# Four joints reordered in a two-layer attention and expert kernel, with products without a reader in TensorE's waits

**Profile.** One profiled execution on the slowest core, in us unless ns is written; L12 is line 12 of the kernel. 1 busy time (PEld: TensorE's weight loads), 2 busy tenths in 40 slices (PEclk: granted clock), 3 DMA queues, 4 the chain that ended last, 5 costly groups with the idle time before them and its releaser, 6 DMA issues.

```text
span 618.5 us, 13060 instructions
## 1 busy us (share of the span) xinstructions
PE 530.9 (86%) x3993; PEld 364.3 (59%) x3993; DVE 424.7 (69%) x1166; ACT 317.2 (51%) x751; POOL 130.1 (21%) x163
## 2 busy tenths in 40 slices
PE   6798777878999999999999299999998369999980
PEld 5677534454666666666666257777775246666650
DVE  3788556651776788788788268999982547754454
ACT  1465455455887554564554035666565038863220
POOL 5110000007500000000366312111110066003440
PEclk9966556577999999999999558999998569999995
DMA  8753426346744344344454882232311326411116
GB/s 227 210 187 136 154 78 181 109 137 187 182 154 141 116 140 162 110 139 161 144 188 147 150 175 75 66 75 76 110 33 31 118 80 200 157 52 44 61 63 192
DMA packets 33965, 79.59 MB, mean 129 GB/s; under 512 B 4856, under 2 KB 21696, under 8 KB 33904
## 3 DMA queue, kind: packets, MB, share of 16 engines
q1 hardware_dynamic: 29872, 67.77, 36.5%
q0 software_dynamic: 4032, 11.02, 6.1%
HBM read 62.53 MB, written 16.24 MB: 127 GB/s over the span
## 4 chain that ended last, share of the span: by engine, by line
PE 70%; DVE 14%; issue 4%; DMA 4%; ACT 4%; POOL 1%; SPq 1%; POOLq 0%; DVEq 0%; ACTq 0%
PE bank L805 26%; PE bank L828 12%; PE bank L816 4%; PE bank L954 3%; DVE region L1583 3%; PE bank L928 3%; PE bank L939 2%; DMA region<-normal_rows,gi 2%; PE bank L777 2%; PE bank L699 2%; PE bank L908 2%; PE bank L880 1%; PE bank L888 1%; DMA whi<-token_results 1%; PE bank L623 1%
## 5 line engine op out<-in xcount | busy, mean ns | idle before, releaser
L805 PE MATMUL bank<-whi,region 128*128 x504 | 172.1, 384 | 0.0
L1266 DVE SCALAR_TENSOR_TENSOR wlo<-stage,whi 128x768 f16<-128x768 f32 x96 | 91.4, 959 | 16.7 <-ACT whi L1002 16.7
L1129 ACT ACTIVATE sg<-bank 128x256 f32<-128x256 f32 x126 | 48.4, 384 | 103.4 <-PE bank L805 102.9
L805 PE MATMUL bank<-wlo,region 128*128 x252 | 96.8, 384 | 0.0
L1479 DVE SCALAR_TENSOR_TENSOR hh<-bank,sg 128x256 f32<-128x256 f32 x126 | 53.3, 423 | 58.9 <-ACT sg L1129 52.1
L553 POOL DMA_INDIRECT token_results<-region,si x42 | 48.3, 1150 | 208.6 <-DVE region L1493 207.3
L1002 ACT ACTIVATE whi<-stage 128x768 f16<-128x768 f32 x96 | 80.5, 847 | 0.0
L805 PEld LDWEIGHTS bank<-whi,region 128*128 128x128 f16 x504 | 49.8, 99 | 47.9 <-issue 2.4
L828 PE MATMUL bank<-whi,hThi 128*128 x252 | 68.8, 273 | 1.2 <-DVE hTlo L1485 1.0
L1583 DVE TENSOR_REDUCE region<-bank 112x1 f32<-112x375 f32 x128 | 64.4, 537 | 6.3 <-PE bank L928 5.8
L828 PE MATMUL bank<-wlo,hThi 128*128 x252 | 68.7, 273 | 0.0
(11 more groups left out here) (240 smaller groups left out, 855.9 us busy)
## 6 DMA issues: line engine op xcount, KB each, us to landing
stage<-in_wst SPq DMA_DIRECT2D x48, 768.0 KB, 4.1
whi<-token_results SPq DMA_DIRECT2D x16, 224.0 KB, 5.5
keys<-region SPq DMA_DIRECT2D x16, 187.5 KB
values<-region SPq DMA_DIRECT2D x8, 375.0 KB
wlo<-keys SPq DMA_DIRECT2D x16, 187.5 KB, 3.8
whi<-values SPq DMA_DIRECT2D x8, 375.0 KB
normal_rows<-xn SPq DMA_DIRECT2D x2, 896.0 KB, 6.5
normal_rows<-xn SPq DMA_DIRECT2D x8, 224.0 KB, 3.3
```

Source lines behind the costliest of these rows:

```text
L805: last = pe.matmul(pb[par][:, :], st[:, s, k, :], mvg[:, w, ds(off + k * 2 * FC, 2 * FC)], start=(n == 0), stop=(n == 3 * KD - 1))
L1129: nc.scalar.activation(sg[:, par, :], pb[par][:, 0:FC], ACT.Silu, scale=1.0 / WSCALE).then_inc(S("silu_ready"), 1)
L1266: nc.vector.scalar_tensor_tensor(wlo[:, w, at], stage[:, v, half * (EW // 2):(half + 1) * (EW // 2)], WSCALE, whi[:, w, at], ALU.mult, ALU ...
```

**Timings so far.**

| | before |
|---|---|
| time, median of 3 runs | 619.92 us |
| time of the profiled execution | 620.57 us |
| span of the profile | 618.5 us |
| TensorE busy, share of the span | 530.9 us, 86% |
| VectorE busy | 424.7 us, 69% |
| ScalarE busy | 317.2 us, 51% |
| share of TensorE in the chain that ended last | 70% |
| mean granted clock of TensorE | 0.862 |
| granted clock from 330 to 340 us, 340 to 350, 350 to 360 | 1.00, 0.61, 0.50 |
| granted clock from 480 to 500 us, 500 to 510, 510 to 520 | 0.50, 0.70, 1.00 |

**Computes.**

```python
# attention 1
q = einsum(query, Wq) + bq; k = einsum(key, Wk) + bk; v = einsum(value, Wv) + bv
out = softmax(q @ k.T) @ v
# experts 1
la = -(x @ gate_W.T) / 0.05
for _ in range(20):
    la = la - logsumexp(la, axis=-1, keepdims=True)
    la = la - logsumexp(la, axis=-2, keepdims=True)
pi = exp(la)
_, top_idx = top_k(pi, 2)                    # two experts per token
...                                          # silu(x @ gate) * (x @ up) @ down, weighted by pi
# attention 2: 16 heads of 16, scale 1 / 4, then concat @ Wo + bo
# experts 2: softmax(x @ router.T), top 2, silu(gate) * up, weighted

x = x + attention1(layernorm(x), ctx)
x = x + experts1(layernorm(x))
x = x + attention2(layernorm(x), ctx)
x = x + experts2(layernorm(x))
```

**Patch.** Five places change.

1. The keys' bias of attention 1 becomes one more column of the folded key weights: its own load and eight products go away.
2. In Sinkhorn's front, the first column step no longer goes through a logarithm and a second exponential: VectorE takes the reciprocal of the column sums and goes on with it. One of three pieces ahead of the iteration moves behind the column maximum on TensorE.
3. The product of attention 2's value bias with its output weights moves from the joint ahead of Sinkhorn into attention 1's last steps, and the addition of its result into the front of routing.
4. The units of attention 2's first batches and of its last step get another order.
5. TensorE makes products that nobody reads (`fill`) into bank 5: 15 after the experts' sums, 13 after the results are sent, 13 after the first batch is gathered, and in the second routing 13 ahead of the mask, 9 ahead of the tiles' experts, and one beside each of six register loads (these were eight).

```diff
-READ_FIRST, READ_THEN = (3, 4), (0, 8)
+FILL_SUMS, FILL_SENT, FILL_RESULT = 15, 13, 13
+FILL_MASK, FILL_RANK = 13, 9
+READ_FIRST, READ_THEN = (3, 4), (0, 6)
...
-BEFORE = {-1: (("xnT1", 0), ("q", 0), ("place0", 0), ("place1", 0)), 7: (("xnT1", 1), ("shift0", 0), ("q", 1)),
-          11: (("place0", 1), ("place1", 1))}
+BEFORE = {-1: (("xnT1", 0), ("q", 0), ("place0", 0)), 1: (("xnT1", 1),), 5: (("place1", 0),), 7: (("q", 1),),
+          11: (("shift0", 0),), 13: (("place0", 1), ("place1", 1))}
+LAST_UNITS = {2: (("avT", -1),), 4: (("xnT2", -2),), 6: (("cat", -1),), 8: (("logits", -2),), 10: (("wo", -1),)}
...
-    for name, step in UNITS.get(h, ()):
+    for name, step in (LAST_UNITS if b == B else UNITS).get(h, ()):
...
-            pe.wait_ge(S("fold_in"), 16 * 4)
+            pe.wait_ge(S("fold_in"), 16 * 3)
...
-                    pe.matmul(f[:, k * C:(k + 1) * C], wq0T[:, e, k * 128:(k + 1) * 128], wk0T[:, e, :],
+                    pe.matmul(f[:, k * (C + 1):(k + 1) * (C + 1)], wq0T[:, e, k * 128:(k + 1) * 128], wk0T[:, e, :],
...
-            for k in range(KD):
-                for e in range(KD):
-                    pe.matmul(f[:, 2 * C + 1 + k:2 * C + 2 + k], wq0T[:, e, k * 128:(k + 1) * 128],
-                              bk0[:, e:e + 1], start=(e == 0), stop=(e == 1))
...
+                if t == B:
+                    pe.wait_ge(S("attn1_in"), 16 * 9)
+                    pe.wait_ge(S("la_ready"), B - NB + 1)
+                    for m in range(KD):
+                        last = pe.matmul(pb[0][0:T, 0:D], bv1[:, m:m + 1].to_broadcast([128, T]), wo1[:, m, :],
+                                         start=(m == 0), stop=(m == KD - 1))
+                    last.then_inc(S("bv_ps"), 1)
...
+            def fill(n):
+                for _ in range(n):
+                    pe.matmul(pb[5][:, :], whi[:, 0, 0:128], whi[:, 0, 0:512], start=True, stop=True)
...
-                    for n in range(AHEAD):
+                    for n in range(AHEAD - 1):
                         piece(n)
...
+                    piece(AHEAD - 1)
...
+                if lay == 1:
+                    fill(FILL_MASK)
                 pe.wait_ge(S("mask_ready"), lay + 1)
...
+                if lay == 1:
+                    fill(FILL_RANK)
                 pe.wait_ge(S("te_ready"), lay + 1)
...
                     pe.reg_load(expert_at[s], te[0:1, s:s + 1])
+                    if lay == 1:
+                        fill(1)
...
-            pe.wait_ge(S("attn1_in"), 16 * 9)
-            pe.wait_ge(S("la_ready"), B)
-            for m in range(KD):
-                last = pe.matmul(pb[3][0:T, 0:D], bv1[:, m:m + 1].to_broadcast([128, T]), wo1[:, m, :],
-                                 start=(m == 0), stop=(m == KD - 1))
-            last.then_inc(S("bv_ps"), 1)
...
+            pe.wait_ge(S("y_acc"), TILES * PHASES[0])
+            fill(FILL_SUMS)
+            pe.wait_ge(S("sent"), 16 * TILES)
+            fill(FILL_SENT)
+            pe.wait_ge(S("gathered0"), 16)
+            fill(FILL_RESULT)
             for name, of in BEFORE[-1]:
                 unit(name, of)
...
-                act.wait_ge(n, 4)
-                nc.scalar.activation(cc[:], pb[0][0:T, 0:E], ACT.Ln).then_inc(S("act_out"), 1)
-                act.wait_ge(n, 5)
-                nc.scalar.activation(pv, lv, ACT.Exp).then_inc(S("act_out"), 1)
...
+                    dve.wait_ge(S("bv_ps"), 1)
+                    ch(nc.vector.tensor_tensor(bo1[:], pb[0][0:T, 0:D], bo1[:], ALU.add))
                     dve.wait_ge(a_out, 1)
...
-                    nc.vector.tensor_copy(cl[:], pb[0][0:T, 0:E]).then_inc(a_in, 1)
-                    dve.wait_ge(a_out, 4)
-                    nc.vector.tensor_tensor(la[:], la[:], over_b(cc[:]), ALU.subtract).then_inc(a_in, 1)
-                    dve.wait_ge(a_out, 5)
+                    ch(nc.vector.reciprocal(cc[:], pb[0][0:T, 0:E]))
...
-                    ch(nc.vector.memset(cc[:], 1.0))
                     sink_turn(2, pi, cc, rr)
...
-            dve.wait_ge(S("bv_ps"), 1)
-            ch(nc.vector.tensor_tensor(bo1[:], pb[3][0:T, 0:D], bo1[:], ALU.add))
             routing(0)
             experts(0)
```

More of the change, by code:

```diff
@@ L145, in build @@
         bq0 = sb("bq0", [128, KD])
-        bk0 = sb("bk0", [128, KD])
         bv0 = sb("bv0", [T, D])
@@ L274, in build @@
         wq0T = carve(128, KD, D)
-        wk0T = carve(128, KD, C)
+        wk0T = carve(128, KD, C + 1)
         wv0 = carve(C, D)
@@ L321, in _ @@
             x_in(0)
-            for dst, src in ((wq0T, "wq0T"), (wk0T, "wk0T"), (bq0, "bq0"), (bk0, "bk0")):
+            for dst, src in ((wq0T, "wq0T"), (wk0T, "wk0T"), (bq0, "bq0")):
                 sp.dma_start(dst[:], a[src]).then_inc(S("fold_in"), 16)
@@ L578, in _ @@
                 for e in range(KD):
-                    pe.matmul(f[:, k * C:(k + 1) * C], wq0T[:, e, k * 128:(k + 1) * 128], wk0T[:, e, :],
+                    pe.matmul(f[:, k * (C + 1):(k + 1) * (C + 1)], wq0T[:, e, k * 128:(k + 1) * 128], wk0T[:, e, :],
                               start=(e == 0), stop=(e == KD - 1))
             for e in range(KD):
-                pe.matmul(f[:, 2 * C:2 * C + 1], wk0T[:, e, :], bq0[:, e:e + 1], start=(e == 0), stop=(e == 1))
-            for k in range(KD):
-                for e in range(KD):
-                    pe.matmul(f[:, 2 * C + 1 + k:2 * C + 2 + k], wq0T[:, e, k * 128:(k + 1) * 128],
-                              bk0[:, e:e + 1], start=(e == 0), stop=(e == 1))
+                pe.matmul(f[:, 2 * C + 2:2 * C + 3], wk0T[:, e, 0:C], bq0[:, e:e + 1], start=(e == 0), stop=(e == 1))
             for e in range(KD):
                 last = pe.matmul(f[:, 2 * C + 3:2 * C + 4], bq0[:, e:e + 1].to_broadcast([128, 128]),
-                                 bk0[:, e:e + 1], start=(e == 0), stop=(e == 1))
+                                 wk0T[:, e, C:C + 1], start=(e == 0), stop=(e == 1))
             last.then_inc(S("fold_ps"), 1)
@@ L609, in folded @@
                 for k in range(KD):
-                    pe.matmul(pb[4 + u][:, 0:T], fold[:, k * C:(k + 1) * C], xnT[:, u, k, :],
+                    pe.matmul(pb[4 + u][:, 0:T], fold[:, k * (C + 1):k * (C + 1) + C], xnT[:, u, k, :],
                               start=(k == 0), stop=(k == 1))
@@ L613, in folded @@
                     last = pe.matmul(pb[u][0:T, 400:401], xnT[:, u, k, :],
-                                     fold[:, 2 * C + 1 + k:2 * C + 2 + k], start=(k == 0), stop=(k == 1))
+                                     fold[:, k * (C + 1) + C:(k + 1) * (C + 1)], start=(k == 0), stop=(k == 1))
                 last.then_inc(S("a_ps"), 1)
@@ L680, in _ @@
                     route(t - 2)
+                if t == B:
[5 more added lines that the diff above has]
+                    last.then_inc(S("bv_ps"), 1)
+            pe.wait_ge(S("la_ready"), B)
             pe.wait_ge(S("const"), 7)
             pe.wait_ge(S("pool_step"), 4)
+            def fill(n):
+                for _ in range(n):
+                    pe.matmul(pb[5][:, :], whi[:, 0, 0:128], whi[:, 0, 0:512], start=True, stop=True)
             def piece(n):
@@ L1014, in _ @@
                     nc.scalar.activation(aT[:, u, :], pb[4 + u][:, 0:T], ACT.Identity,
-                                         bias=fold[:, 2 * C:2 * C + 1]).then_inc(S("a_sb"), 1)
+                                         bias=fold[:, 2 * C + 2:2 * C + 3]).then_inc(S("a_sb"), 1)
                 if 0 <= t - 1 < B:
@@ L1039, in routing @@
                 if lay == 1:
-                    act.wait_ge(n, 5 + 2 * 3 + 1)
+                    act.wait_ge(n, 3 + 2 * 3 + 1)
                     nc.scalar.activation(pv, lv, ACT.Exp).then_inc(S("act_out"), 1)
@@ L1096, in routing @@
                     done = upto
-                    act.wait_ge(n, i * 2 + 6)
+                    act.wait_ge(n, i * 2 + 4)
                     nc.scalar.activation(log_r[:], taken_r[:], ACT.Ln).then_inc(S("act_out"), 1)
                     nc.scalar.activation(log_c[:], taken_c[:], ACT.Ln).then_inc(S("act_out"), 1)
-                    act.wait_ge(n, i * 2 + 7)
+                    act.wait_ge(n, i * 2 + 5)
                     to = pi2 if i % 2 == 0 and i + 1 < SINK_SEGS else pi
@@ L1357, in take_in @@
                     def take_in(j):
-                        dve.wait_ge(a_out, j * 3 + 7)
+                        dve.wait_ge(a_out, j * 3 + 5)
                         ch(nc.vector.tensor_tensor(la[:], la[:], over_e(log_r), ALU.add))
@@ L1380, in routing @@
                                 nc.vector.reciprocal(taken_c[:], pb[0][0:T, 0:E]).then_inc(a_in, 1)
-                                dve.wait_ge(a_in, j * 2 + 6)
+                                dve.wait_ge(a_in, j * 2 + 4)
                             else:
@@ L1385, in routing @@
                                 ch(nc.vector.tensor_tensor(cc[:], cc[:], back_c[:], ALU.mult))
-                                dve.wait_ge(a_out, (j - 1) * 3 + 8)
```

(9 more changed lines are left out.)

**Estimate beforehand.** TensorE leads the chain of waits, with gains at four joints where it waits or runs at half clock: 1.5 + 2.6 + 2.0 + 5 + 1.5 = 12.6 us, so about 607 us, 8 times in 10 between 601.5 and 612.5.

**Effect.** Faster: a run takes 1.1% less time than it did.

The changed kernel took 611.62 us (median of 4 runs, 610.90 to 617.14) against 619.12 us before (617.84 to 620.47). The ratio is 0.9892, with a 95% interval of 0.9852 to 0.9931: 1.1% faster. The profiled execution has a span of 610.2 us, 8.3 us less than before. TensorE is busy for longer, 541.8 us instead of 530.9, in a shorter span: the added products count as busy.

What follows compares the result with a forecast made beforehand.

Steps and rivals of the forecast that it cites:

- The start: Kernel's start: eight small bias products, 1.71 us on the chain, become one more column, with one load fewer ahead; 1.5 us.
- The value bias product: Ahead of Sinkhorn: made earlier, product (VectorE idle 2.27 us) and addition (0.42 us) fall into other waits; 2.6 us.
- Sinkhorn's front: From copy to first multiplication: a reciprocal of about 0.2 us replaces logarithm, exponential and two table loads; 2.0 us.
- Attention 2's front: Before attention 2's first scores: added products give full clock, halving the 2.05 us query product; with moved work, 5 us.
- Attention 2's end: Last units of attention 2: reordering them gains about 0.7 us, part of a net 1.5 us.
- The products ahead of the mask: Second routing: thirteen added products at half clock take 5.5 us in a wait of 3.31 us; up to 2.2 us late.
- The gain of 2 us that was set against it: First tile of experts 2: product pitch of 0.42 us should halve if the clock stays up; about 2 us.
- The way to slower: All five groups of added products: half clock, each 2 to 3 us late, about 12 us; 624 us, chance of slower 0.02.

**Why the prediction was right in its direction and its range, and where its sum was wrong.**

The prediction said 607 us, 12.6 us less than before, with 601.5 to 612.5 as its range; the kernel took 611.62 us, 7.5 us less than the runs beside it. The main cause of the gain is the three parts ahead of the first experts (the keys' bias as a column, the value bias product moved into attention 1, the shorter front of Sinkhorn): with these alone, and everything around attention 2 as before, the kernel took 613.51 us against 620.13 us, 6.6 us less, a ratio of 0.9894 (0.9855 to 0.9933), where the whole change has 0.9892 (0.9852 to 0.9931). With the new order of attention 2's units besides, and no product without a reader, it took 611.32 us beside the same runs of the kernel before, a ratio of 0.9866 (0.9829 to 0.9902): the order brings about 2 us more, though the two intervals overlap. The products without a reader added nothing that can be measured: the changed kernel, which has them all, took 611.62 us.

Below, the lead of a step is how many us earlier it starts than in the kernel before, from one execution of each kernel.

**The start** was put at 1.5 us, for eight bias products of 1.71 us and a load. It brought 1.0 us: the first products of attention 1 moved from 11.49 to 10.47 us, and its last logits by 1.04 us. The products did go, but one load fewer did not let TensorE start earlier: it started at 5.88 us and not at 5.21, since the last load landed at 5.83 us instead of 5.17. It started later than before, at 5.49 to 6.24 us, in all seven executions with this part; no run shows why.

**The value bias product** was put at 2.6 us. It brought 2.7: the lead grows from 1.04 us at the last logits to 3.73 at Sinkhorn's first row maximum, and the addition fits into a wait for ScalarE.

**Sinkhorn's front** was put at 2.0 us, a reciprocal for a logarithm, an exponential and two table loads. From VectorE's first step behind the column sum to the first multiplication it is 0.24 us instead of 2.29, so 2.05 us. What the prediction missed is that it is worth more once the value bias product is gone: with that product moved and the old front kept, the column maximum waited 1.2 us behind the third piece of keys and values on TensorE (ready at 73.20 us, transposed from 74.42). That run took 617.42 us, a ratio of 0.9944 (0.9921 to 0.9967), against 0.9894 with the shorter front and the moved piece. The new place of the piece was part of the change, but the prediction put no time to it.

**Attention 2's front** was put at 5 us, and this is the step that failed. It argued that the query product of 2.05 us and its neighbours stand on the path at half clock, and that added products would keep the clock up. Only about 1 us of the 5, half of the query product, was worked out from a measured duration; the rest was an estimate without a sum. The query product did fall to 1.15 us. But the lead was 7.79 us at the first transpose and 7.90 at the output product of batch 0: 0.1 us for the whole front. Three things stand against the rest:

- The first scores also need a transfer of constant rows. In the changed kernel it landed at 346.76 us, 0.18 us after ScalarE had placed the query (346.58), and ended TensorE's wait of 0.88 us: a query that is ready earlier finds the transfer still under way. In a kernel with more added products, whose clock was at 1.00 all through the front, it landed 1.1 us after the query was placed, at 349.19 us against 348.09.
- VectorE takes one maximum per head, 0.47 us each, and 16 of these stand behind the first scores, whatever TensorE's clock is.
- The clock fell again inside the front, to a mean of 0.61 from 350 to 360 us and 0.56 from 360 to 370. The lead had grown to 10.03 us at the first product of values, and went back to 7.90.

The clock alone does not account for the 5 us: in that kernel the granted clock stayed at 1.00 from 340 to 370 us, it took 611.27 us, and the front still gained 1.5 us, not 5. In that run the products behind each score made a score 0.6 us long, so what the front would gain at full clock without them stays open; no run gained more than 1.9 us here. The front from its first transpose to batch 0's output product:

| kernel | from, to | us |
|---|---|---|
| before | 349.56, 389.91 | 40.35 |
| old order, no added products | 344.00, 384.25 | 40.25 |
| the whole change | 341.77, 382.01 | 40.24 |
| new order, no added products | 344.04, 383.17 | 39.13 |
| old order, added products | 342.00, 381.95 | 39.95 |
| new order, added products, none ahead of the mask | 343.65, 382.14 | 38.49 |
| new order, more added products, clock at 1.00 | 343.28, 382.12 | 38.84 |

The whole change and the kernel with none ahead of the mask are the same program up to that point, and stand 1.75 us apart, with the clock at a mean of 0.61 and of 0.50 from 350 to 360 us and at 0.56 and 0.66 from 360 to 370. Without added products the order of the units is worth about 1 us here (40.25 against 39.13), and two executions of one program differ by more than that.

**Attention 2's end** was put at 0.7 us for the order. From batch 6's output product to the last logits it takes 475.47 - 462.26 = 13.21 us instead of 15.82, 2.6 us less; without the added products 14.57, 1.25 us less, at a clock of 0.50. The rest goes with the clock, which in the changed kernel's profile stayed up longer (the last output product took 1.09 us instead of 2.02). That the added products kept it up is not shown: the nearest of them stand over 120 us ahead. The prediction had not counted on it, so this part is luck.

**The products ahead of the mask** were a named risk: up to 2.2 us late if they run at half clock. In the changed kernel's profile that is what happened. Thirteen of them took 5.62 us, and the mask's products started 2.05 us after the mask was ready. In two other kernels with the same 13 the clock rose to 1.00 before their end, they took 4.5 us, and the mask waited 0.9 us. From the mask's products to the first fetch of rows it took 7.20 us with them in all three, and 7.56 without: 0.36 us came back. Taken out, the mask's products start with the mask again, and the kernel took 611.02 us, no clear difference. The gain of 2 us that was set against it, a full clock in the first tile of experts 2, did not come: the first gate products there still stand 0.43 us apart, behind two waits of 1.02 and 1.17 us for the fetched rows, and the clock was 0.61 on the mean from 490 to 500 us. The sum was off as well: 0.7 for the order and 2 for the clock, less 2.2, make 0.5, and the 1.5 us that stood there suppose a delay of only 1.2. The page TensorE: Matmul & The Clock Gate of the Trainium skill gives 426.7 ns from start to start of 512-column products at 1.2 GHz and 215.7 ns at 2.4 GHz (section "Wait — 56ns, not 53.3ns?"); the trace agrees, with 0.43 us from 493.14 to 493.57 and 0.22 us from 498.67 to 498.89 for the gate products of 512 columns.

**The way to slower** was that every group of added products ends late, by about 12 us in all, and the early gains vanish: 624 us. Taken at its word that is about 632 us, 12 above the 619.92 before. It did not come, since only the group ahead of the mask held anything up: behind the last group at attention 2's front TensorE still waited 0.27 us for VectorE, behind the group ahead of the tiles' experts 2.44 us for VectorE, and behind those beside the register loads 1.02 us for the fetched rows.

In sum, by the leads of the two profiled executions: 1.0 + 2.7 + 2.1 at the start, 1.9 that the prediction did not have (the lead grows from 5.87 us at Sinkhorn's first multiplication to 7.79 at attention 2's first transpose), 0.1 at attention 2's front, 2.6 at its end, less 2.0 ahead of the mask, make 8.4 us, the 8.41 that the step behind the second experts shows. No run shows the 1.9 us as an effect of the change, and at least a large part is the course of one execution: the lead stands at 7.77 us already when the first experts send their first results, ahead of any added product, and in five other executions of a program that is the same up to there it stands at 5.59 to 7.49 us. So the time lies inside the range, near its upper end, with the largest term of the sum almost gone and with gains in its place that the prediction did not have; that much of it is luck.

**What to carry to other kernels.**

Ahead of pricing a stretch by one engine's clock, list what else its first consumer waits for: here with a transfer and VectorE's maxima beside it, a front that TensorE's durations put at 5 us gave 0.1 to 1.9. Products that only keep the clock up are best sized by their time at half clock and placed where the wait is at least that long: here thirteen took 5.62 us in a wait of 3.31 us, and held the path up by 2.05 us. Ask also whether they pay at all: here the kernel was as fast without them. Work that leaves a joint may bring the next thing in the queue onto the path (here a piece of keys and values for later, 1.2 us), so a joint is to be read again after each removal. A lead read from one execution of each kernel carries the course of that execution, here up to 2 us at one step of the same program, so compare it over several kernels that share the program up to there.

**What the runs showed of the hardware.**

The granted clock takes a different course in executions of the same program: up to the second routing, the changed kernel and the one without the products ahead of the mask are identical, and the one ran attention 2's front with means of 0.88, 0.61 and 0.56 over three stretches of 10 us from 340 us on, the other with 0.98, 0.50 and 0.66. The kernel with the early parts alone gave times from 611.51 to 614.82 us. The page TensorE: Matmul & The Clock Gate of the Trainium skill says in its section "What's actually happening" that the number of products made at the lower clock differs from run to run of one kernel; the two traces agree, as far as their clocks go.

The transfer of constant rows at attention 2's front landed 8.0 to 9.1 us behind its issue in the four profiles where TensorE waited for it, for 0.88 to 1.62 us.
